# Expert weights with two natural and two turned buffers, and only the turned down weights kept in DRAM for the second expert stage

**Trace summary.** How to read it: one execution, slowest core, us unless ns; L and a number is a source line. 1 busy time by engine, 2 the same in 40 slices (tenths; PEclk the granted TensorE clock), 3 DMA queues, 4 the chain that set the end, 5 groups by cost and what they waited for, 6 DMA issues and landing times. The chain is left out here.

```text
span 7821.5 us, 109122 instructions
## 1 busy us (share of the span) xinstructions
PE 6803.4 (87%) x32880; PEld 5431.3 (69%) x32881; DVE 3938.4 (50%) x5518; ACT 2336.0 (30%) x3591; POOL 1981.2 (25%) x2164
## 2 busy tenths in 40 slices
PE   4677777777777777699999899999899999999998
PEld 2566666666666556578888677777788888888886
DVE  9454554544544545466666534343444444444443
ACT  5222222222222222145555522222332232222222
POOL 0233333333332333200000000000444444444443
PEclk9888888888888888899999899999999999999999
DMA  8877777777777777411111223232544544544453
GB/s 282 218 196 195 195 198 195 197 191 197 196 200 208 200 210 202 126 65 44 47 48 48 77 93 111 98 113 91 211 173 162 188 172 163 182 177 182 167 188 111
DMA packets 487837, 1235.35 MB, mean 158 GB/s; under 512 B 43362, under 2 KB 310114, under 8 KB 458848
## 3 DMA queue, kind: packets, MB, share of 16 engines
q1 hardware_dynamic: 341472, 793.05, 33.9%
q0 software_dynamic: 127872, 408.00, 15.9%
q10 hardware_dynamic: 18432, 33.56, 1.1%
HBM read 821.31 MB, written 440.40 MB: 161 GB/s over the span
## 5 line engine op out<-in xcount | busy, mean ns | idle before, releaser
L77 PE MATMUL m_ps_o<-m_w_hi,m_m_hi 128*128 128x512 f32 x2112 | 871.7, 413 | 701.6 <-DVE m_w_lo L917 693.8
L732 POOL DMA_INDIRECT m_xg<-normalized_rows,m_x_at x1080 | 1184.0, 1096 | 474.6 <-issue 256.8
L77 PEld LDWEIGHTS m_ps_o<-m_w_hi,m_m_hi 128*128 128x128 f32 x2112 | 414.8, 196 | 816.0 <-DVE m_w_lo L917 707.7
L77 PE MATMUL m_ps_g<-m_w_hi,m_x_hi 128*128 128x512 f32 x2112 | 860.9, 408 | 71.1 <-DVE m_x_lo L930 70.9
L78 PE MATMUL m_ps_o<-m_w_lo,m_m_hi 128*128 128x512 f32 x2112 | 862.0, 408 | 0.0
L79 PE MATMUL m_ps_o<-m_w_hi,m_m_lo 128*128 128x512 f32 x2112 | 860.5, 407 | 0.0
L79 PE MATMUL m_ps_g<-m_w_hi,m_x_lo 128*128 128x512 f32 x2112 | 838.5, 397 | 0.0
L78 PE MATMUL m_ps_g<-m_w_lo,m_x_hi 128*128 128x512 f32 x2112 | 838.5, 397 | 0.0
L79 PE MATMUL m_ps_u<-m_w_hi,m_x_lo 128*128 128x512 f32 x2112 | 837.5, 397 | 0.0
L77 PE MATMUL m_ps_u<-m_w_hi,m_x_hi 128*128 128x512 f32 x2112 | 837.1, 396 | 0.0
L78 PE MATMUL m_ps_u<-m_w_lo,m_x_hi 128*128 128x512 f32 x2112 | 836.6, 396 | 0.0
(11 more groups left out here) (261 smaller groups left out, 12628.0 us busy)
## 6 DMA issues: line engine op xcount, KB each, us to landing
m_nat<-n_L_ffn_gate_weight_dram SPq DMA_DIRECT2D x132, 512.0 KB, 10.0
m_nat<-in_L_ffn_up_weight_dram SPq DMA_DIRECT2D x132, 512.0 KB, 8.5
turned_weights_g<-m_turned_g SPq DMA_DIRECT2D x32, 2048.0 KB, 18.2
turned_weights_u<-m_turned_u SPq DMA_DIRECT2D x32, 2048.0 KB, 14.4
m_nat<-n_L_ffn_down_weight_dram SPq DMA_DIRECT2D x128, 512.0 KB, 8.4
turned_weights_d<-m_turned_d SPq DMA_DIRECT2D x32, 2048.0 KB, 17.0
m_turned_g<-turned_weights_g SPq DMA_DIRECT2D x32, 2048.0 KB, 8.8
m_turned_u<-turned_weights_u SPq DMA_DIRECT2D x32, 2048.0 KB, 10.9
```

The lines of the kernel that those rows point to most:

```text
L77: nc.tensor.matmul(out, x_hi, w_hi, start=start, stop=False)
L732: nc.gpsimd.indirect_dma_start(xg[t.par][:, b * 256:(b + 1) * 256], None, self.xn.rearrange("n (a h) -> (n a) h", a=4), bass.IndirectOffse ...
```

**Timings so far.**

- time, median of 3 runs: 7816.43 us (7810.38 to 7816.49)
- the profiled execution: time, span: 7823.3 us, 7821.5 us
- TensorE (PE) busy: 6803.4 us, 87% of the span
- VectorE (DVE) busy: 3938.4 us, 50%
- ScalarE (ACT) busy: 2336.0 us, 30%
- first MoE stage, with routing: about 0 to 3,250 us of the span
- second MoE stage: about 5,490 us to the end
- median from issue to landing: a 2 MB store of turned gate, up, down: 18.2, 14.4, 17.0 us
- median from issue to landing: a 2 MB load of turned gate, up, down: 8.8, 10.9, 8.0 us
- median from issue to landing: one of four 512 KB loads of natural gate, up, down: 10.0, 8.5, 8.4 us

**Reference program.**

```python
x = x + 0.5 * _L0_ffn_ref(_layernorm(x), gate_weight, up_weight, down_weight, topk_idx, topk_weight)
x = x + _L0_attn_ref(_layernorm(x), wq, wk, wv, wo, inv_freq)
x = x + 0.5 * _L0_ffn_ref(_layernorm(x), gate_weight, up_weight, down_weight, topk_idx, topk_weight)

# _L0_ffn_ref: 4096 tokens of width 1024, 4 of 32 experts each, inner width 512
xs = x[tok_sorted]
g = ragged_dot(xs, swapaxes(gate_weight, 1, 2), group_sizes)   # gate_weight (32, 512, 1024)
u = ragged_dot(xs, swapaxes(up_weight, 1, 2), group_sizes)     # up_weight   (32, 512, 1024)
hmid = silu(g) * u
o = ragged_dot(hmid, swapaxes(down_weight, 1, 2), group_sizes) # down_weight (32, 1024, 512)
y = zeros((n, h)).at[tok_sorted].add(o * flat_weight[perm][:, None])
```

**Patch.** There are two natural buffers, one that gate and down share and one for up, and two turned buffers shared in the same way. The loads of an expert's natural matrices are issued as soon as the buffer's last user is turned, one to several tiles ahead. Where an expert starts (`e_down`), VectorE turns the next expert's gate and up after the down's low parts; where the next tile starts an expert (`e_next`), it turns that expert's down at the end of the body. In the first stage only the turned down matrix is stored; the second stage loads it back and turns gate and up from the natural weights again.

```diff
-            self.turned_w = [dram(f"turned_weights_{kind}", (E, P, 8 * BANK)) for kind in "gud"]
+            self.turned_down = dram("turned_down_weights", (E, P, 8 * BANK))
...
+            keeps, kept = routing is not None, routing is None
+            nat_gd = sb("nat_gate_down", [P, UNIT])
+            nat_u = sb("nat_up", [P, UNIT])
+            nat = (nat_gd, nat_u, nat_gd)
...
+            turned_gd = sb("turned_gate_down", [P, UNIT])
+            turned_u = sb("turned_up", [P, UNIT])
+            turned = (turned_gd, turned_u, turned_gd)
...
+                def load_after(turned_kind, e, kind, e_next):
+
+                    sp.wait_ge(turned_done[turned_kind], e * PAIRS + PAIRS)
+                    load_nat(sp, kind, e_next)
...
+                def expert(e, e_next):
+                    if keeps:
+                        load_after(GATE, e, DOWN, e)
+                        load_after(UP, e, UP, e_next)
+                        load_after(DOWN, e, GATE, e_next)
+                        sp.dma_start(kept_rows(e), turned_gd[:]).then_inc(down_moved, 16)
+                    else:
+                        load_after(GATE, e, GATE, e_next)
+                        load_after(UP, e, UP, e_next)
+                        sp.wait_ge(lo_done[GATE], e * PAIRS + PAIRS)
+                        sp.dma_start(turned_gd[:], kept_rows(e)).then_inc(down_moved, 16)
...
                 def turn(kind, e, first=False):
 
-                    u = unit(kind, e)
-                    dve.wait_ge(nat_in, u * 64 + 64)
+                    if kept and kind == DOWN:
+                        return
+                    dve.wait_ge(nat_in[kind], e * 64 + 64)
                     if not first:
-                        dve.wait_ge(copied[kind], e * 16)
-                        dve.wait_ge(lo_done[kind], e * PAIRS)
+                        if kind == DOWN:
+                            dve.wait_ge(lo_done[GATE], e * PAIRS + PAIRS)
+                        elif kind == GATE:
+                            dve.wait_ge(lo_done[DOWN], e * PAIRS)
+                            if keeps:
+                                dve.wait_ge(down_moved, e * 16)
+                        else:
+                            dve.wait_ge(lo_done[UP], e * PAIRS)
...
+                    def body(e_next, e_down):
+                        if not last:
+                            x_parts(At(t.n + 1, None, 1 - t.par))
+                        if e_down is None:
+                            if e_next is not None:
+                                lo(GATE, e_next)
+                            middle()
+                            if e_next is not None:
+                                lo(UP, e_next)
+                            middle_lo()
+                            if e_next is not None:
+                                turn(DOWN, e_next)
+                        else:
+                            middle()
+                            middle_lo()
+                            if first:
+                                turn(DOWN, 0)
                             lo(DOWN, e_down)
-                        if turns and e_next is not None:
-                            turn(GATE, e_next + 1)
+                            turn(GATE, e_down + 1)
+                            turn(UP, e_down + 1)
```

More of the change, by code:

```diff
@@ L568, in moe @@
         nc = self.nc
-        turns = routing is not None
         with self.phase() as ctx:
@@ L577, in moe, with load_nat, load_first @@
             down_d = self.down.rearrange("e (b s) (a i) -> e a s b i", s=Q, a=4)
[L578 to L582, removed]
+            GATE, UP, DOWN = range(3)
+            keeps, kept = routing is not None, routing is None
+            nat_gd = sb("nat_gate_down", [P, UNIT])
+            nat_u = sb("nat_up", [P, UNIT])
+            nat = (nat_gd, nat_u, nat_gd)
+            nat_in = self.sems(ctx, f"{name}_nat_in", *"gud")
+            natural = (gate_d, up_d, down_d)
+            def load_nat(sp, kind, e):
+                source = natural[kind]
                 rows = source[e] if isinstance(e, int) else source[bass.ds(e, 1)].rearrange("o a s b h -> (o a) s b h")
                 for a in range(4):
[L586 to L591, removed]
+                    dst = nat[kind][a * Q:(a + 1) * Q, :].rearrange("s (b h) -> s b h", b=source.shape[3])
+                    sp.dma_start(dst, rows[a]).then_inc(nat_in[kind], 16)
+            def load_first(sp):
+                load_nat(sp, GATE, 0)
+                load_nat(sp, UP, 0)
+            if routing:
+                routing(load_first)
+            turned_gd = sb("turned_gate_down", [P, UNIT])
+            turned_u = sb("turned_up", [P, UNIT])
+            turned = (turned_gd, turned_u, turned_gd)
             w_hi = sb("w_hi", [P, GU + DN, BANK], F32R)
@@ L613, in moe @@
             xg_in = self.sems(ctx, name, "xg_in0", "xg_in1")
+            down_moved, = self.sems(ctx, name, "down_moved")
             hi_done = self.sems(ctx, f"{name}_hi", *"gud")
             lo_done = self.sems(ctx, f"{name}_lo", *"gud")
-            copied = self.sems(ctx, f"{name}_copied", *"gud")
             turned_done = self.sems(ctx, f"{name}_turned", *"gud")
-            GATE, UP, DOWN = range(3)
             def by_block(a):
@@ L631, in turned_pair @@
                 return turned[kind][:, i * 2 * BANK:(i + 1) * 2 * BANK]
[L633 to L642, removed]
             def switch_at(eng, n):
@@ L681, in _ @@
             def _(sp):
[L682 to L720, removed]
@@ new lines, in load_after, with kept_rows @@
+                def load_after(turned_kind, e, kind, e_next):
+                    sp.wait_ge(turned_done[turned_kind], e * PAIRS + PAIRS)
+                    load_nat(sp, kind, e_next)
+                if not routing:
+                    load_first(sp)
+                def kept_rows(e):
+                    rows = self.turned_down
+                    return rows[e] if isinstance(e, int) else rows[bass.ds(e, 1)].rearrange("o p w -> (o p) w")
+                def expert(e, e_next):
[9 more added lines that the diff above has]
+                        sp.dma_start(turned_gd[:], kept_rows(e)).then_inc(down_moved, 16)
@@ L722, in _ @@
+                with sp.Fori(0, E - 1) as j:
+                    expert(j, j + 1)
+                expert(E - 1, E - 1)
+                if keeps:
+                    sp.wait_ge(down_moved, E * 16)
             @block.gpsimd
@@ L850, in hi @@
                 def hi(kind, e):
-                    if not turns:
-                        act.wait_ge(copied[kind], e * 16 + 16)
+                    if kept and kind == DOWN:
+                        act.wait_ge(down_moved, e * 16 + 16)
                     for i in range(PAIRS):
-                        if turns:
+                        if keeps or kind != DOWN:
                             act.wait_ge(turned_done[kind], e * PAIRS + (i + 1))
@@ L863, in tile, with middle @@
                 def tile(t, last=False):
+                    first = isinstance(t.n, int) and t.n == 0
+                    def middle(e_up=None):
+                        if e_up is not None:
+                            act.wait_ge(gu_done, t.n + 1)
+                            hi(UP, e_up)
+                        act.wait_ge(mt_done, t.n + 1)
+                        nc.scalar.copy(m_hi[:].rearrange("p k t -> p (k t)"), ps_m[:]).then_inc(mhi_done, 1)
                     def body(e_next, e_down):
@@ L868, in body @@
                         act.wait_ge(gate_done, t.n + 1)
-                        if not (isinstance(t.n, int) and t.n == 0):
+                        if not first:
                             act.wait_ge(mt_done, t.n)
                         nc.scalar.activation(by_block(mid), by_column(ps_g), ACT.Silu).then_inc(silu_done, 1)
[L872 to L879, removed]
+                        if e_down is None:
+                            if e_next is not None:
+                                hi(GATE, e_next)
+                            middle(e_next)
+                        else:
+                            middle()
+                            if not first:
                                 act.wait_ge(down_done, t.n)
                             hi(DOWN, e_down)
+                            if e_next is not None:
+                                hi(GATE, e_next)
+                                hi(UP, e_next)
                     by_switch(act, t, body)
@@ L897, in turn @@
                 def turn(kind, e, first=False):
-                    u = unit(kind, e)
-                    dve.wait_ge(nat_in, u * 64 + 64)
+                    if kept and kind == DOWN:
+                        return
+                    dve.wait_ge(nat_in[kind], e * 64 + 64)
                     if not first:
-                        dve.wait_ge(copied[kind], e * 16)
-                        dve.wait_ge(lo_done[kind], e * PAIRS)
+                        if kind == DOWN:
+                            dve.wait_ge(lo_done[GATE], e * PAIRS + PAIRS)
```

(50 more changed lines are left out.)

**Forecast.** TensorE was taken as the bound: always busy in the second stage, 77% in the first. 7,816 - 750 + 85 + 85 + 110 + 10 = about 7,356, with a little more 7,370 us; range 7,260 to 7,500.

**After the run.** The edit saved 4.1% of the run time.

The changed kernel took 7488.9 us, median of 4 runs (7487.4 to 7491.7), against 7813.4 us of the kernel before: a ratio of 0.9586, 95% interval 0.9569 to 0.9602, so 4.1% faster. The first stage became about 500 us shorter and the second about 145 us longer.

The account below looks back on a forecast made before the run.

Parts of the forecast that it names:

- The wait that goes: First stage: down matmuls wait for low parts of the down weights, 693.8 us, 21.7 per expert; claimed to go.
- the two load waits of 12 us: First stage, VectorE: 12.31 us for the up load and 11.69 for the down load; both claimed to go.
- 750 gained: First stage: 132 tiles times 5.7 us saved, the matmuls' wait and the slow clock after it.
- 195 given back: First stage: 85 us for the middle product behind VectorE's turns, 110 us for the gate's turn waiting on a store.
- The new stall: Expert starts, both stages: 9.2 us of turns delay the middle product and transposes; 2.6 us per expert, 85 us per stage.
- late gathers and the clock: A little added for late gathers and a clock that dips after short stalls: about 7,356 became 7,370 us.
- The store of the down: First stage: the gate's turn waits for this store, issued 14 us before, landing in about 17; 3.5 us per expert, 110 us.
- The transfers: Second stage DMA share above 0.48, below 0.74; rival: transfers limit the first stage, 8,290 us; chance of slower 0.02.
- Starts: Second stage's start: natural loads and turns ahead of its first matmul cost some 10 us.

**Why the prediction was right, and which terms were mis-sized.**

The change makes the kernel 325 us faster because the weights' loads no longer start when VectorE already needs them. With one natural buffer in place of two, and everything else of the change kept, the first expert stage took 3056.6 us from its first gate matmul to its last, against 2545.9 with two and 3045.7 in the kernel before. Leaving only two of the three stores out of the kernel before moved it by a ratio of 0.9991 (0.9982 to 1.0001). So it is the loads that run ahead, and neither the fewer stores nor the new order on VectorE by itself. Not shown is what a second buffer is worth in the old order, or what the two stores would cost in the changed kernel.

- The wait that goes. The prediction took TensorE's one wait per expert, 693.8 us of down matmuls waiting for low weights, and the two load waits of 12 us that cause it, to go in full. Right: 7.9 us are left of it in the changed kernel's trace, and no turn waits for a load in the steady part. The first stage was 776 us longer than the second, which does the same work unbroken in 2269.2 us, and is now 277 us longer than that: 500 us shorter, where 555 were forecast (750 gained, 195 given back).
- The new stall from turning gate and up in one block ahead of the middle product, and with it ahead of TensorE's transposes. It was named and its wait was sized well, 2.6 us against 2.3 measured in the second stage. But the step from wait to time was mis-sized: the prediction took the wait itself as the cost, 85 us for 32 experts, and left some 14 us for late gathers and the clock together. The second stage grew by 145 us: 127 us in 31 stalls, 4.1 us each, and 18 us at its first expert. In every stall the transposes are 2.4 us late and the gate follows them 0.8 us later than usual. In 18 of the 31 the granted clock then falls to 0.50 (1.2 GHz), where matmuls start 0.43 us apart, before it is back at 1.00 (2.4 GHz), where they start 0.235 us apart; that adds 0.9 to 1.6 us. In the other 13 the clock stays at 1.00 behind the same wait. With the turns cut to a quarter of their columns the stage was full again and took 2280.5 us, 2269.2 before the change. The Trainium skill, in "TensorE: Matmul & The Clock Gate", Part 1, gives 426.7 ns between starts of 512-column matmuls at 1.2 GHz, which the trace has; for 2.4 GHz it gives 215.7 ns, and here the measurement, 235 ns, decides.
- The store of the down, which the gate's turn waits for in the first stage. Named, and sized at 3.5 us per expert, 110 us, though the prediction's own figures, issued 14 us before and landing in 17, differ by 3. The trace has 1.9 us: the store was issued 16.6 us before the gate's turn could start and lands after 18.3. The kernel without that store was about 70 us faster than the changed kernel.
- The transfers. The prediction held that more natural loads in the second stage would not limit it. Right: its DMA share rose from 0.48 to 0.64, and with the short turns TensorE was busy in all of 1,600 us at a share of 0.66. In the first stage late transfers do cost: each stall behind the first expert's has a wait of 1.0 to 1.3 us for sums in front of it, which with the block's 2.3 and the store's 1.9 us makes up its 5.4 us, and without the store the stall was 3.5 us. The prediction had no term of its own for it, only its share of the 14 us.
- Starts. The first matmul of the second stage waits 37.4 us and not 28.5 for its input, 9 us where 10 were forecast. Not forecast: the first stage's first gate matmul comes 9.6 us later (208.6 us against 199.0). With one natural buffer, and so only one 2 MB load ahead of the routing, it came at 198.9 us again.

The sum with the measured parts: -500 in the first stage, +145 in the second, +11 between them, +10 at the start, -334 us of span. The forecast of 7,370 us was 119 us low. The two stages gave back 277 and 145 us, 128 more than the 280 and 14 that the prediction had for it. What the stalls cost beyond their waits is the term that was missing: 1.8 us in each of 31 stalls of the second stage and 2.8 in each of the first, 143 us. The late sums add 35 us and the first experts of the two stages 40; the smaller waits for the store and for the block take some 50 and 20 us off again. That the total came out inside the range owes something to these two.

**What to carry to other kernels.**

When an engine waits for a load that starts only as its buffer comes free, look at who waits behind it before counting bytes: a second buffer was worth some 500 us in the first stage, and 134 MB fewer stores nothing that could be told from noise by themselves. Work that is moved out of such a gap lands somewhere in an in-order queue; put it where the next instruction that the bottleneck needs is more than its length away, or cut it into pieces of the slack's size (here 9.2 us were put into a slack of 6.6: low parts end at 6444.6, transposes due at 6453.1, 1.9 us of other work between). Count with it every wait that stands ahead of the moved work in the same queue: in the first stage 1.2 us for sums and 1.9 us for a store were passed on to TensorE in full. Price a short stall of TensorE by the time to the next full-speed matmul, not by the wait: here 2.3 us of wait cost 3.2 to 4.8.

**What the runs showed of the hardware.**

- The same short stall did not always bring the clock down. In the second stage 31 stalls were alike: 2.27 us idle, four transposes, half a microsecond more of idle where the clock had not fallen by then. In 13 of them the granted clock stayed at 1.00; in 18 it fell to 0.50, and the mean over the 8 us from the transposes on was 0.79 or 0.80. In the stall read above it fell 2 us after the idle time had ended and stayed there for about 3 us.
- Behind each of the 32 waits of 21 to 25 us in the kernel before, TensorE's matmuls ran slow for 2.7 to 6.1 us, which cost 1.3 to 2.9 us. A stall a tenth as long cost up to 1.6 us by the clock.
- A 2 MB natural load, in four transfers of 512 KB, took 14 to 16 us from its issue to the first turn, and VectorE's waits for it did not change when two of three stores beside it went (11.9 and 11.4 us for an expert with them gone, 12.2 and 11.4 with them, in the same window), though the DMA share fell from 0.74 to 0.64.
